# Moving the forward stage's input loads from SyncE's DMA queue to ScalarE's

**Profile.** One profiled execution on the slowest core, in us unless ns is written; L12 is line 12 of the kernel. 1 busy time (PEld: TensorE's weight loads), 2 busy tenths in 40 slices (PEclk: granted clock), 3 DMA queues, 4 the chain that ended last, 5 costly groups with the idle time before them and its releaser, 6 DMA issues. The chain is left out here.

```text
span 964.9 us, 17627 instructions; the slowest of 8 cores (950.2 to 964.9 us)
## 1 busy us (share of the span) xinstructions
PE 713.0 (74%) x6858; PEld 498.3 (52%) x6858; DVE 592.6 (61%) x1610; ACT 346.1 (36%) x641; POOL 177.5 (18%) x158
## 2 busy tenths in 40 slices
PE   3999999991874565666665655545699999997877
PEld 3999898981542233333333333333245544566766
DVE  4899888851793356765555577425498787733113
ACT  3687766750221011111111111001687665723111
POOL 2555554430110000000000000005032224100000
PEclk9999989995786777776777768767799999999889
DMA  8799999985699999999999999644373334442342
GB/s 271 200 274 268 309 291 300 328 227 172 202 326 324 349 328 337 338 346 337 325 345 344 339 334 339 242 120 132 97 216 94 97 89 131 135 121 70 87 145 119
DMA packets 66595, 227.90 MB, mean 236 GB/s; under 512 B 18352, under 2 KB 42928, under 8 KB 53584
## 3 DMA queue, kind: packets, MB, share of 16 engines
q1 hardware_dynamic: 58272, 216.41, 70.6%
q0 software_dynamic: 2368, 6.03, 2.2%
q10 hardware_dynamic: 5872, 4.33, 1.6%
HBM read 191.69 MB, written 17.83 MB: 217 GB/s over the span
## 5 line engine op out<-in xcount | busy, mean ns | idle before, releaser
L670 PE MATMUL B_pm<-L_w,B_sz 128*32 128x256 f32 x2016 | 179.5, 519 | 138.2 <-DMA L_w<-in_L_conv_w 125.7
L670 PEld LDWEIGHTS B_pm<-L_w,B_sz 128*32 128x32 f32 x2016 | 80.4, 141 | 219.7 <-issue 106.8
L622 DVE TENSOR_TENSOR B_cross<-B_pm,L_diag 128x1024 f32<-128x1024 f32 x64 | 78.4, 1224 | 144.2 <-PE B_pm L670 143.1
L485 PE MATMUL A_ph<-A_fh,A_xn 128*128 128x68 f32 x1024 | 132.0, 285 | 0.0
L485 PEld LDWEIGHTS A_ph<-A_fh,A_xn 128*128 128x128 f32 x1024 | 130.1, 203 | 2.9
L587 ACT ACTIVATE B_sz<-B_pd 32x256 f32<-32x256 f32 x128 | 47.9, 374 | 223.5 <-PE B_pd L651 220.7
L627 DVE TENSOR_REDUCE B_r<-B_cross 128x128 f32<-128x1024 f32 x64 | 78.1, 1220 | 2.2
L579 POOL COPY B_t<-L_modes 128x1024 f32<-128x1024 f32 x15 | 15.6, 1042 | 326.1 <-PE B_pd L651 326.1
L496 PE MATMUL A_pz<-A_rows,A_fw 128*128 128x272 f32 x256 | 71.2, 424 | 0.5 <-ACT A_rows L352 0.5
L1256 ACT ACTIVATE C_square<-C_wk,K_shut 128x2048 f32<-128x2048 f32 x32 | 62.9, 1992 | 7.1 <-DVE C_wk L1405 7.1
L352 ACT ACTIVATE A_rows<-A_ph 128x340 f32<-128x340 f32 (+1 forms) x96 | 43.9, 469 | 55.9 <-PE A_ph L485 55.9
(11 more groups left out here) (179 smaller groups left out, 1081.9 us busy)
## 6 DMA issues: line engine op xcount, KB each, us to landing
L_w<-in_L_conv_w SPq DMA_DIRECT2D x58, 2048.0 KB, 27.9
L_once<-in_x SPq DMA_DIRECT2D x14, 1024.0 KB, 11.0
L_w<-in_x SPq DMA_DIRECT2D x12, 1024.0 KB, 14.2
L_w<-in_L_conv_w SPq DMA_DIRECT2D x20, 512.0 KB, 10.2
spectra<-A_z SPq DMA_DIRECT2D x126, 64.0 KB, 7.1
A_x<-in_x SPq DMA_DIRECT2D x6, 1024.0 KB, 13.3
L_modes<-spectra SPq DMA_DIRECT2D x12, 512.0 KB
C_copies<-C_xt SPq DMA_DIRECT2D x40, 128.0 KB, 4.1
```

Of the source, the lines that this page charges most:

```text
L485: ins = pe.matmul(P_h[b][:, (g - lo) * width:(g - lo + 1) * width], XN[n % 2][:, g * 128:g * 128 + 128], fh[:, :], start=True, stop=True)
L622: dve.tensor_tensor(cross[:], P_m[half][:, :].rearrange("p (n b) -> p n b", b=8), l0.diag[:].unsqueeze(1).broadcast_to([128, 128, 8]), ALU ...
L670: ins = pe.matmul(P_m[half][kg * 32:kg * 32 + 32, at:at + 256], SZ[kw % 2][:, 2 * half + k2, hh * 4 + kg, 2 * s:2 * s + 2] .rearrange("p r ...
```

**Timings so far.**

| what | value |
|---|---|
| time, median of 3 runs | 973.52 us (971.04 to 974.25) |
| the profiled execution's own time | 966.7 us |
| its span, slowest core (core 6) | 964.9 us |
| spans of the 8 cores | 950.2 to 964.9 us |
| DVE busy, whole span | 592.6 us (61%) |
| PE busy, whole span | 713.0 us (74%) |
| queue q1: bytes, share of the 16 DMA engines | 216.41 MB, 70.6% |
| queue q10: bytes, share of the 16 DMA engines | 4.33 MB, 1.6% |

**Task.**

```python
X = rfftn(gn(x), s=(2*d - 1, 2*h - 1, 2*w - 1), norm='ortho')
oc1 = einsum('dhwi,iodhw->dhwo', X[:m1, :m2, :m3, :], w1)      # 16 modes on each axis
oc2 = einsum('dhwi,iodhw->dhwo', X[:m1, -m2:, :m3, :], w2)     # and three more corners
...
x = x + irfftn(out_ft, ...)[:d, :h, :w, :]
```

**Change tried.** The loads of `in_x` are taken out of SP's program and put into ACT's. ACT issues the first three before its loop and `load(s + 3)` at the head of step `s`, ahead of its first copy out of PSUM, and waits for the same two semaphores as SP did. All else that SP issues keeps its order. ACT's queue carried two 64 KB stores in this stage before.

```diff
         @block.sync
         def _(sp):
-            def load(s):
-                sp.dma_start(X[s % BUFS], xv[s]).then_inc(x_in[s % BUFS], 16)
-
-            load(0)
             sp.dma_start(st.avg[:], consts["avg"]).then_inc(st.avg_in, 16)
-            load(1)
             for dst, name in ((fh, "fh0"), (fw, "fw0")):
                 sp.dma_start(dst[:], consts[name]).then_inc(s_const, 16)
-            load(2)
             for s in range(STEPS):
-                if s + 3 < NP:
-                    if s + 3 >= BUFS:
-                        for e in s_xn.values():
-                            sp.wait_ge(e, s + 3 - BUFS + 1)
-                    load(s + 3)
                 if s == 4:
...
+            def load(s):
+                act.dma_start(X[s % BUFS], xv[s]).then_inc(x_in[s % BUFS], 16)
+
+            for s in range(3):
+                load(s)
             for s in range(NP + 1):
+                if s + 3 < NP:
+                    if s + 3 >= BUFS:
+                        for e in s_xn.values():
+                            act.wait_ge(e, s + 3 - BUFS + 1)
+                    load(s + 3)
                 if s >= 1:
                     keep_rows(s - 1, 0)
```

**Effect.** About level: a run takes 0.5% more time than it did.

With the loads on ScalarE's queue the kernel takes 976.57 us (median of 23 runs) beside 970.57 us for the kernel before (23 runs): a ratio of 1.005, 95% interval 1.0032 to 1.0068. It is slower by about 4.9 us, half a per cent. The medians hold every run, also those in which the cores of one half of the chip were granted a lower clock; the ratio leaves these out, which is why it gives 4.9 us and the medians 6.0. The forecast was reckoned from 973.52 us, a median of three. The profiled execution took 973.27 us; the slowest core is now core 1, with a span of 971.5 us (core 6 and 964.9 us before).

The account below looks back on a forecast made before the run. From 100 to 200 us the forward stage was held by full DMA engines, with DVE waiting 6.4 us for queued loads. Taking 4 us of that as gain, 973.5 - 4 = 969.5 us, between 961 and 979.

Parts of the forecast that it names:

- DVE and PE are near full while inputs arrive in time: Forward stage: DVE busy 24.43 of 25 us from 75 to 100 us; 6.4 us idle before input loads from 100 to 200.
- Loads on their own queue land in well under 11 us: Forward stage: loads, landing in 11.0 to 14.2 us in the shared queue, land sooner; most of 6.4 us of waits goes.
- What loads gain, stores and read-backs lose: DMA engines full, same bytes: some gain returns as waits for Z buffers or at the depth hand-over; 4 of 6.4 us kept.
- A gain in the forward stage moves the end by as much: Depth stage starts when the forward stage ends, so the 4 us gained there comes off the total time.
- The strongest way to a slower time: From 100 to 200 us, loads take 14.2 us against 13 us lead: 20 us lost at worst, 983 us; slower 0.25.

**Why the prediction was wrong.**

The main cause of the loss is that VectorE now waits for stores: 8.0 us per core on average, none in the kernel before. The forward stage's read-back steps ask for about 9.5 MB in 25 us, more than the DMA engines move in that time (7.3 to 7.7 MB on one core), so something is late there in either kernel. Before, the loads stood in SyncE's queue with all else and were waited for. Once they have a queue of their own, the loads no longer wait behind the stores, and what is left on SyncE's queue (stores, read-backs of `spectra`, weight pieces) falls behind instead: in the first read-back steps, from 85 to 110 us, it had 41.7% of the engines' time where it had 52.8% (mean of the cores), though from 80 to 190 us it had 45.4% after 46.5%. The stores stand behind the read-backs, the longest took 23.4 us to land instead of 13.6, and VectorE finds none of its four Z buffers free. With the read-backs moved out of these steps not one core waited for a store up to 156 us, where the changed kernel lost 4.4 us per core.

- *DVE and PE are near full while inputs arrive in time, and 6.4 us of waits for inputs are there to be won from 100 to 200 us.* Right. Over all cores the waits for inputs after the first fell by 4.4 us, from 5.9 to 1.5.
- *Loads on their own queue land in well under 11 us.* Right in direction, less in size: the median is 10.0 us, after 11.0 to 14.2.
- *What loads gain, stores and read-backs lose, and some of it comes back as waits for Z buffers.* The mechanism was named, and this is the step that failed, by its size: of the 6.4 us to be won 4 were kept as gain, which left 2.4 us for all that comes back, and the waits for stores alone came to 8.0 us. No number stood behind the 2.4. The prediction knew that the engines were full, but did not add up what a read-back step asks of them, and did not set the landing of a store against four buffers of 5.6 us.
- *Nothing was said of the start.* So it was put at zero. The first load now shares the engines with constants and a weight piece that SyncE issues at once instead of behind the loads. The first statistics start at 9.0 us instead of 7.3, another 1.7 us; with the first four loads back on SyncE's queue they start at 7.3 us again.
- *A gain in the forward stage moves the end by as much.* Not so for a gain in these runs. With a fifth Z buffer, spread read-backs and the old start together the last statistics start 4.4 us earlier than before the change, and the depth stage does not; the ratio to the kernel before is 1.0001 (0.9976 to 1.0026). VectorE's last result is ready 3.9 us earlier there, but SyncE issues its last store at 215.4 us, as before (215.6), because it is still issuing what stands ahead of it; the read-backs that the depth stage needs wait for that store. The DMA engines are busy too, at 0.95 from 210 to 220 us on one core, when PE has nothing left.
- *The strongest way to a slower time: loads issued later by ScalarE are waited for, 983 us.* It did not happen; inputs are waited for less, and an issue takes ScalarE about 0.55 us.

The sum as measured is +1.7 - 4.4 + 8.0 = +5.3 us, beside a depth stage that starts 4.9 us later and a ratio of 1.005 (1.0032 to 1.0068). A close fit of that sum is in part chance, since only 3.4 us of the delay are there when the last statistics start. That 976.57 us lies between the 961 and 979 us of the forecast is no merit of its mechanism: a gain of 4 us was forecast, and a loss of 4.9 us came.

The Trainium skill, "DMA: Bandwidth & Descriptors", section "Issuing engines are not separate DMA queues", says that issuing from several engines "will only save the time on the sequencer". The traces agree that it adds no bandwidth, at 265 GB/s before and 262 to 265 after on the eight cores from 0 to 240 us, though the bytes up to the hand-over are the same in both; they show beside it that it changes who waits, by 8.0 us here.

Three things stay open. A fifth buffer alone left the time at 1.0029 (1.0007 to 1.0051), and spread read-backs alone at 1.0019 (0.9999 to 1.004); the intervals overlap with that of the change, so that only the three edits together part from it clearly. What sets the hand-over once compute is ahead, the bytes that are left or SyncE's issues in their order, is read from the traces; no run took either away. And with the three edits together the kernel is no faster than before, so a further cost of two queues is not ruled out by a run.

**What to carry to other kernels.**

Before a stream gets a queue of its own, add up per step what each queue is asked for and compare the sum with what the DMA engines move. Where it is more, as in the read-back steps here, the new queue takes no wait away: it moves it to what is left on the old one. Then count the buffers behind that queue against its longest landing, not its median, which stayed near 7.7 us here while the maximum rose by 9.8 us. A share that one window shows is not a promise: from 150 to 190 us on core 1 SyncE's queue had between 30.2% and 57.8% of the engines' time in stretches of 10 us. None of the orders tried here was faster than the kernel before, read-backs later included; whether fewer bytes would be, no run shows.

**What the hardware showed that was not expected.**

An issue itself can stall the engine that issues it. A 64 KB store took SyncE a median of 0.58 us to issue and up to 5.4 us (core 1 after the change), and eight of them took 17.32 us, with nothing to wait for in between. It is no effect of the change alone: in the kernel before the longest issue of a store took 3.4 to 3.9 us on the eight cores, and 4.3 to 6.9 us after. The landing time of a store counts from its own issue, so it leaves out what the issues ahead of it cost. On ScalarE's queue no issue of a load took more than 1.9 us on any core.
